# Attention 0's value products and score bias as f32r parts, with the transposed probabilities split on VectorE, more dense products a step, and the shared expert's first load moved ahead of a store

## The chip, the core and the metric

The kernel runs on one core of a Trainium2 chip. TensorE (PE, with its weight loads shown apart as PEld), VectorE (DVE), ScalarE (ACT), GpSimd (POOL) and SyncE (SP) each run their own list of instructions and meet only at semaphores; PE writes to PSUM, and DMA queues move data between DRAM and SBUF and within SBUF. The metric is device microseconds of one execution.

## The reference

Four residual layers follow one another on `x` of 8 x 512 x 256 in f32, with a context of 8 x 64 x 256. The change touches the first layer and the way into the second. The first is a cross attention (scale and layer norm as shown; `Wo` is applied to the input plus the attended values):

```python
queries = x @ Wq.T + bq
keys = content_embeddings @ Wk.T + bk
values = content_embeddings @ Wv.T + bv
scores = jnp.einsum('bqc,bkc->bqk', queries, keys) * scale
attn = jax.nn.softmax(scores, axis=-1)
attended = jnp.einsum('bqk,bkc->bqc', attn, values)
return (x + attended) @ Wo.T + bo
...
x = x + _L0_xattn_ref(_layernorm(x), ctx_1024, ...)
x = x + _L0_ffn_ref(_layernorm(x), ...)
x = x + _L1_xattn_ref(_layernorm(x), ctx_1024, ...)
x = x + _L1_ffn_ref(x, ...)
```

The second layer has one shared expert (GEGLU) and eight experts of which the router picks one a token; the third is another cross attention, the fourth a feed-forward layer with weights and activations quantised to 8 bits.

## The kernel before

All engines' programs are written out by hand; the order in each is the order of the code, and semaphores named in the code tie them. Attention 0 is folded: keys times `Wq` give `score_w` and a bias row `score_b` per batch (64 keys each, `KV`), and values times `Wo` plus `bo` give `value_o`, 64 rows of 256 for each batch. So a batch of 512 rows needs its layer norm, a transpose, the scores, a softmax, and one product of normalised rows with `Wo` and probabilities with `value_o`. The rows and `Wo` are split in f32r parts, high and low (`xnT_hi`, `xnT_lo`, `WoT_hi`, `WoT_lo`, three products for one); the probabilities (`probsT`) and `value_o` are f32, and so is the bias product of one row of ones.

The loop of attention 0 is skewed over its eight batches: step s (from -1 to 8) turns rows and scores batch f = s+1, gives the output of batch b = s, and takes batch h = s-1 through the next layer's norm (`rows_all`), its transpose and the router's product with `Wg_sb`. On PE, in `step` of `attend(0)`, the order is: dense products that keep PE busy (`keep_busy_early`), the transposes of probabilities (`turn_probs`), the transposes of rows (`turn_rows`), the first half of the output (`out_bank(b, 0)`, two tiles of 128 rows), the score bias and scores (L806, L811), one dense product, the transposes of `rows_all` (L831), the second half, and the router's product. On DVE, in its `step`: statistics of the next batch (`first_stats`), `normalise` of batch h (L1337), the addition of the first output half (L1416), the softmax in five instructions with the exponential on ACT between (L1435 to L1459), the second addition, statistics, and in steps -1 to 6 a share of the quantisation of layer four's weights (`quantise_down` of `raw_down` behind steps -1 and 0, `quantise_inner` of `raw_inner` behind 1 to 6; L1368 to L1374 in both). On POOL: the reciprocal roots (L500), the row splits (`split_rows`, L515 and L517) and, behind the rows of batch 0, two splits of the shared expert's weights (`shared_low`, L494).

SP issues the loads, then `place_values(0)` (copies of the folded values from pairs of batches, 128 partitions, to 64 partitions a batch), then ends the setup, at which every engine waits for all others (`end_phase`, "setup_done"). In the loop it stores each batch's transposed rows (`store_rows`, L387) to DRAM, from where the shared expert loads them (`load_rows`, L390). ACT splits the first of them (`sx_hi`, L1105) in step 8 and then copies the turned quantised weights (`copy_quantised`, L1046), which PE's next transposes into the same banks wait for.

## Time and profile before

| | |
|---|---|
| median of 3 runs | 1070.92 us (1069.79 to 1074.74) |
| the profiled execution | 1081.91 us, span 1080.1 us |
| mean granted clock of TensorE | 0.948 of full |
| busy: PE, PEld, DVE, ACT, POOL | 989.3, 789.1, 526.8, 404.1, 453.4 us |
| attention 0, setup included | the first 188 us of the span |

The times of rows are from the start of the span. A granted clock of 1.00 is 2.4 GHz, and 0.50 is 1.2 GHz. A busy share is of the whole span; what a stretch is limited by is read in that stretch.

### The profile page before, as it was taken

Reading aid. Unit: us, or ns where it says so; the run is one execution under the profiler, and the core shown is the slowest. Engines: PE = TensorE matmul, PEld = TensorE weight load, DVE = VectorE, ACT = ScalarE, POOL = GpSimd, SP = SyncE. Lnnn points to the kernel's source line nnn. Section 1 sums busy time; section 2 is a strip of 40 time slices with the busy share of each in tenths; the row PEclk is TensorE's granted clock in tenths of the full one; section 3 lists DMA queues with packets and bytes.
Section 4 is the critical chain, followed back from the end, with each engine's and each line's share of the span. In section 5 each row is a group of like instructions: output and inputs, shape, how many; then the busy total and the mean of one; then the engine's idle time right before and its main releaser. Section 6 shows DMA issues by size and latency. Waiting matters only on the chain.

```text
span 1080.1 us, 18032 instructions
## 1 busy us (share of the span) xinstructions
PE 989.3 (92%) x5514; PEld 789.1 (73%) x5528; DVE 526.8 (49%) x1038; ACT 404.1 (37%) x675; POOL 453.4 (42%) x277
## 2 busy tenths in 40 slices
PE   6899998999999989999999999999999799877764
PEld 3567776788788878888888888888888676632233
DVE  2387762645733432332333232333246458739987
ACT  3433323332233322323233232323223256557585
POOL 3444340277600018360888492771078042115212
PEclk9798987999999999999999999999999979979999
DMA  9560001133300003140244222320032011100028
GB/s 306 164 209 40 40 39 59 39 122 137 130 0 19 19 10 107 54 146 29 68 141 145 103 68 107 116 93 24 20 93 69 1 40 59 60 0 0 1 26 130
DMA packets 49363, 81.93 MB, mean 76 GB/s; under 512 B 5552, under 2 KB 37296, under 8 KB 49328
## 3 DMA queue, kind: packets, MB, share of 16 engines
q0 software_dynamic: 14928, 43.52, 13.0%
q1 hardware_dynamic: 32192, 37.69, 10.7%
q10 hardware_dynamic: 2208, 0.28, 0.2%
q8 instruction: 19, 0.31, 0.1%
q14 instruction: 16, 0.13, 0.0%
HBM read 53.95 MB, written 26.48 MB: 74 GB/s over the span
## 4 chain that ended last, share of the span: by engine, by line
PE 80%; DVE 8%; ACT 5%; issue 4%; DMA 1%; DVEq 0%; SPq 0%; ACTq 0%; POOL 0%; POOLq 0%
PE ps L924 20%; PE ps L885 15%; PE ps L663 12%; PE ps L951 10%; PE ps L896 6%; PE ps L932 3%; PE ps L811 3%; PE ps L654 2%; PE ps L770 2%; PE ps L659 1%; PE ps L939 1%; DVE s_lo L1572 1%; PE ps L806 1%; ACT h_all L1291 1%; ACT sx_hi L1105 1%
## 5 line engine op out<-in xcount | busy, mean ns | idle before, releaser
L486 POOL TENSOR_TENSOR ring<-stage,ones_f 128x2048 fp32r<-128x2048 f32 x27 | 97.8, 3621 | 227.9 <-DVEq L129 112.8
L924 PE MATMUL ps<-ring,x_hi 128*128 x624 | 178.7, 408 | 2.3 <-DVE x_lo L1595 2.3
L885 PE MATMUL ps<-sx_hi,ring 128*128 128x512 f32 x512 | 169.4, 397 | 2.7 <-SPq L129 2.2
L1585 DVE TENSOR_TENSOR hid<-ps,gelu 128x512 f32<-128x512 f32 x78 | 53.9, 691 | 163.7 <-ACT gelu L1217 163.7
L924 PEld LDWEIGHTS ps<-ring,x_hi 128*128 128x128 f32 x624 | 112.6, 190 | 24.8 <-issue 2.9
L488 POOL TENSOR_TENSOR ring<-stage,ring 128x2048 fp32r<-128x2048 f32 x27 | 125.2, 4638 | 2.1
L951 PE MATMUL ps<-ring,hT_hi 128*128 x624 | 116.9, 288 | 1.2 <-DVE hT_lo L1589 1.2
L885 PEld LDWEIGHTS ps<-sx_hi,ring 128*128 128x128 f32 x512 | 96.6, 189 | 23.8 <-SPq L129 2.4
L1217 ACT ACTIVATE gelu<-ps 128x512 f32<-128x512 f32 x78 | 46.6, 597 | 174.7 <-PE ps L924 174.7
L885 PE MATMUL ps<-sx_lo,ring 128*128 128x512 f32 x256 | 101.0, 395 | 0.0
L1589 DVE TENSOR_TENSOR hT_lo<-ps,hT_hi 128x512 fp32r<-128x512 f32 x78 | 53.4, 686 | 95.4 <-ACT hT_hi L1222 95.4
L924 PE MATMUL ps<-ring,x_lo 128*128 x312 | 98.8, 398 | 0.0
L951 PEld LDWEIGHTS ps<-ring,hT_hi 128*128 128x128 f32 x624 | 96.8, 191 | 1.5 <-issue 1.4
L896 PE MATMUL ps<-ring,s_hi 128*128 128x256 f32 x512 | 95.4, 285 | 2.5 <-DVE s_lo L1572 1.8
L1568 DVE TENSOR_TENSOR s_hid<-ps,s_hid 128x512 f32<-128x512 f32 x64 | 44.1, 689 | 98.1 <-PE ps L885 98.1
L500 POOL TENSOR_TENSOR rstd<-var_eps,neg_half 128x4 f32<-128x4 f32 x32 | 33.1, 1035 | 136.8 <-DVE var_eps L1331 134.3
L896 PEld LDWEIGHTS ps<-ring,s_hi 128*128 128x128 f32 x512 | 82.4, 191 | 9.5 <-DVE s_lo L1572 5.7
L951 PE MATMUL ps<-ring,hT_lo 128*128 x312 | 88.2, 283 | 0.0
L1572 DVE TENSOR_TENSOR s_lo<-s_hid,s_hi 128x512 fp32r<-128x512 f32 x64 | 68.5, 1071 | 39.8 <-ACT s_hi L1210 39.8
L1210 ACT CAST s_hi<-s_hid 128x512 fp32r<-128x512 f32 x64 | 39.6, 619 | 110.4 <-DVE s_hid L1568 110.4
L896 PE MATMUL ps<-ring,s_lo 128*128 128x256 f32 x256 | 72.4, 283 | 0.0
L924 PEld LDWEIGHTS ps<-ring,x_lo 128*128 128x128 f32 x312 | 58.9, 189 | 13.9
(252 smaller groups left out, 1772.6 us busy)
## 6 DMA issues: line engine op xcount, KB each, us to landing
stage<-in_L_ffn_W_dram POOLq DMA_DIRECT2D x24, 1024.0 KB, 6.2
rows_dram<-zeros SPq DMA_DIRECT2D x1, 4992.0 KB, 16.2
xb<-rows_dram SPq DMA_DIRECT2D x39, 128.0 KB, 2.0
y_dram<-y_sb SPq DMA_DIRECT2D x39, 128.0 KB, 1.7
rowsT_dram<-xn2T SPq DMA_DIRECT2D x8, 512.0 KB, 2.6
sx<-rowsT_dram SPq DMA_DIRECT2D x8, 512.0 KB, 3.3
out_dram<-x_sb SPq DMA_DIRECT2D x7, 512.0 KB, 3.0
out_dram<-y_q POOLq DMA_DIRECT2D x7, 512.0 KB, 6.0
```

The lines of the kernel that those rows point to most:

```text
L486: pool.tensor_tensor(out=hi, in0=stage[:, n, :], in1=ones_f[:, 0:1].to_broadcast([P, PIECE]), op=ALU.mult).then_inc(sem("hi_split"), 1)
L488: pool.tensor_tensor(out=lo, in0=stage[:, n, :], in1=hi.bitcast(F32), op=ALU.subtract).then_inc(sem("piece_split"), 1)
L663: ins = pe.matmul(dst, lhsT, rhs, start=(n == 0), stop=(n == len(pairs) - 1))
L885: ins = pe.matmul(ps[:, 2 * q + m % 2, :], shared_piece(buf, q, part, k, m * P, P), xs[:, k, :], start=(k == 0 and part == 0 and xs is sx_ ...
L896: ins = pe.matmul(ps[:, 4 + j // 2, (j % 2) * C:(j % 2 + 1) * C], hs[m % 4][:, j * P:(j + 1) * P], shared_piece(buf, 2, part, m, 0, C), st ...
L924: ins = pe.matmul(ps[:, 2 * half + u, :], xs[:, k, :], ring_flat[:, ds(w + at, HALF)], start=(k == 0 and xs is x_hi and part == 0), stop=( ...
L951: ins = pe.matmul(ps[:, 7, 0:C], hs[half][:, m, :], ring_flat[:, ds(w + at, C)], start=(half == 0 and m == 0 and hs is hT_hi and part == 0 ...
L1217: act.activation(gelu[half][:, :], ps[:, 2 * half, :], ACT.Gelu).then_inc(sem(f"gelu{half}"), 1)
L1568: dve.tensor_tensor(out=here, in0=ps[:, 2 + m % 2, :], in1=here, op=ALU.mult).then_inc(sem("s_hid"), 1)
L1572: dve.tensor_tensor(out=s_lo[m % 4][:, :], in0=here, in1=s_hi[m % 4][:, :].bitcast(F32), op=ALU.subtract).then_inc(sem("s_lo"), 1)
L1585: dve.tensor_tensor(out=hid[half][:, :], in0=ps[:, 2 * half + 1, :], in1=gelu[half][:, :], op=ALU.mult).then_inc(sem(f"hid{half}"), 1)
L1589: dve.tensor_tensor(out=hT_lo[half][:, :, :].rearrange("p m t -> p (m t)"), in0=ps[:, 4 + half, :], in1=hT_hi[half][:, :, :].rearrange("p ...
```

## The change

In attention 0 the values and the probabilities become f32r parts. DVE adds the bias to the values, casts them (`pair_hi`) and subtracts (`pair_lo`), now behind the end of setup; SP, also behind it, places both with four DMAs in `value_s`, high parts in partitions 0 to 63, low parts in 64 to 127. The probabilities are normalised twice side by side (`probs_twice`, 2 x 64 columns), so that one transpose gives them in both partition halves; ACT casts that to `pT_hi` on 128 partitions, and DVE subtracts to get `pT_lo` as the first instruction of its step. A tile's value product is then two f32r products: `pT_hi` on 128 rows with high and low values at once, and `pT_lo` on 64 rows with the high values. The score bias has its high part in row 0 and its low part in row 32 of a 33-row f32r operand, the rest zero.

Dense products go from two and one to four and two a step (four at the second place in steps 7 and 8, where one and six stood), and ten new ones stand ahead of PE's end of setup. `zeros` is written at POOL's start, and its store to `rows_dram` needs only that. `diag` moves on DVE from step 1 to step 7. On SP the first `load_rows(0)` goes ahead of the seventh store, and the wait for seven stores goes. POOL's first row split waits for the four placements.

```diff
@@ sync @@
             for odd in range(2):
-                sp.dma_start(value_o[n][:, :, :].rearrange("k (p o) c -> k p o c", o=2)[:, :, odd, :],
-                             value_pair[n][odd * KV:(odd + 1) * KV, :, :]).then_inc(sem(f"values_placed{n}"), 16)
+                for part in (((value_s[0:KV, :, :].bitcast(F32), pair_hi[:, :, :].bitcast(F32)), (value_s[KV:P, :, :].bitcast(F32), pair_lo[:, :, :].bitcast(F32))) if n == 0 else ((value_o1[:, :, :], value_pair[1]),)):
+                    sp.dma_start(part[0].rearrange("k (p o) c -> k p o c", o=2)[:, :, odd, :],
+                                 part[1][odd * KV:(odd + 1) * KV, :, :]).then_inc(sem(f"values_placed{n}"), 16)
+        end_phase(sp, "setup_done")
         place_values(0)
-        end_phase(sp, "setup_done")
         place_values(1)
-        sp.wait_ge(sem("zeros_made"), 1)
+        sp.wait_ge(sem("constants_made"), 1)
...
         store_rows(0)
-        with sp.Fori(1, B - 1) as i:
+        sp.wait_ge(sem("rows_stored"), 16)
+        with sp.Fori(1, B - 2) as i:
             store_rows(i)
         sp.wait_ge(sem("at_scored"), B)
-        sp.wait_ge(sem("rows_stored"), 16 * (B - 1))
         load_rows(0)
+        store_rows(B - 2)
         store_rows(B - 1)
@@ gpsimd @@
+            if isinstance(f, int) and f == 0:
+                pool.wait_ge(sem("values_placed0"), 64)
             apart(pool, ("at_xT", f + 1), (f"at_out{half}", f))
@@ tensor @@
         values_of(0, 6)
+        keep_busy_early(0, 10)
         end_phase(pe, "setup_done")
...
+                    at_least(pe, "at_pT_lo", b + 1)
+                    for tok, dst in tiles:
+                        pe.matmul(dst, pT_hi[:, tok], value_s[:, b, :], start=False, stop=False)
+                        ins = pe.matmul(dst, pT_lo[:, tok], value_s[0:KV, b, :], start=False, stop=(tok.start != 2 * half * P))
...
-                    pe.wait_ge(sem("values_placed0"), 32)
+                    pe.wait_ge(sem("values_placed0"), 64)
...
-                    keep_busy_early(0, 2)
+                    keep_busy_early(0, 4)
...
-                    pe.matmul(ps[:, 2, 0:TB * KV], ones_f[0:1, :], score_b[n][:, ds(f * KV, KV)].unsqueeze(1).to_broadcast([1, TB, KV]),
+                    pe.matmul(ps[:, 2, 0:TB * KV], ones_r[:, :], score_b[n][:, ds(f * KV, KV)].unsqueeze(1).to_broadcast([33, TB, KV]),
...
-                    keep_busy_early(6, 1 if s < B else 6)
+                    keep_busy_early(6, 2 if s < B - 1 else 4)
@@ scalar @@
+                if n == 0:
+                    act.copy(pT_hi[:, :], ps[:, 3, :]).then_inc(sem("at_pT"), 1)
...
                     shared_rows_high(0)
+                    act.wait_ge(sem("rows_zeroed"), 16)
                     for u in range(4):
                         copy_quantised(u)
@@ vector @@
+            if n == 0:
+                link(ins)
+                link(dve.tensor_copy(pair_hi[:, :, :], value_pair[0][:, :, :]))
+                ins = dve.tensor_tensor(out=pair_lo[:, :, :], in0=value_pair[0][:, :, :], in1=pair_hi[:, :, :].bitcast(F32), op=ALU.subtract)
+            ins.then_inc(sem("values_dve"), 1)
...
+        score_bias_low(0, 5, 1)
+        end_phase(dve, "setup_done")
         keep_values(0, 6, bo_row)
-        end_phase(dve, "setup_done")
...
+                if n == 0 and has(b):
+                    at_least(dve, "at_pT", b + 1)
+                    dve.tensor_tensor(out=pT_lo[:, :], in0=ps[0:KV, 3, :], in1=pT_hi[0:KV, :].bitcast(F32), op=ALU.subtract).then_inc(sem("at_pT_lo"), 1)
...
-                if n == 0 and isinstance(s, int) and s == 1:
-                    dve.wait_ge(sem("piece_split"), 3)
+                if n == 0 and isinstance(s, int) and s == 7:
                     dve.wait_ge(sem("down_quant"), KC)
```

DVE, from the end of step -1 into step 0, before: the first quantisation of the down weights (`raw_down`), then the statistics of batch 2 and the first addition of outputs.

```order
L1372 TENSOR_TENSOR raw_down<-raw_down,down_inv 128x704
L1373 TENSOR_SCALAR raw_down<-raw_down 128x704
L1374 TENSOR_SCALAR raw_down<-raw_down 128x704
L1324 BN_STATS stats_64<-x_sb 128x6 x4
L1328 BN_AGGR mv_66<-stats_64 128x2 x4
L1331 TENSOR_SCALAR var_eps_68<-mv_66 128x4
L1416 TENSOR_TENSOR x_sb<-x_sb,ps 128x512
```

The same place of the changed kernel, where `pT_lo` is the low part of batch 0's probabilities.

```order
L1414 TENSOR_TENSOR raw_down<-raw_down,down_inv 128x704
L1415 TENSOR_SCALAR raw_down<-raw_down 128x704
L1416 TENSOR_SCALAR raw_down<-raw_down 128x704
L1465 TENSOR_TENSOR pT_lo<-ps,pT_hi 64x512
L1354 BN_STATS stats_67<-x_sb 128x6 x4
L1358 BN_AGGR mv_69<-stats_67 128x2 x4
L1361 TENSOR_SCALAR var_eps_71<-mv_69 128x4
L1459 TENSOR_TENSOR x_sb<-x_sb,ps 128x512
```

The low part stands behind the quantisation and ahead of the statistics; nothing else moved here.

SP, from the values' placement to the first loads for the shared expert, before: `value_o` takes the placements, `rowsT_dram<-xn2T` is a store of a batch's rows (the second of the three rows is the body of a loop over batches 1 to 6), and `sx<-rowsT_dram` the load.

```order
L375 DMA value_o_94<-value_pair_98 64x4x256 x2
L375 DMA value_o_89<-value_pair_111 64x4x256 x2
L381 DMA rows_dram<-zeros 128x39x256
L387 DMA rowsT_dram<-xn2T 128x1024
...
L387 DMA rowsT_dram<-xn2T 128x1024
...
L390 DMA sx<-rowsT_dram 128x1024
L387 DMA rowsT_dram<-xn2T 128x1024
L390 DMA sx<-rowsT_dram 128x1024
```

The same stretch of the changed kernel; its loop of stores runs over batches 1 to 5.

```order
L382 DMA value_s<-pair_hi 64x4x256
L382 DMA value_s<-pair_lo 64x4x256
L382 DMA value_s<-pair_hi 64x4x256
L382 DMA value_s<-pair_lo 64x4x256
L382 DMA value_o_92<-value_pair_115 64x4x256 x2
L388 DMA rows_dram<-zeros 128x39x256
...
L394 DMA rowsT_dram<-xn2T 128x1024
...
L397 DMA sx<-rowsT_dram 128x1024
L394 DMA rowsT_dram<-xn2T 128x1024 x2
L397 DMA sx<-rowsT_dram 128x1024
```

Two placements became four, and the load passed the seventh store.

PE, in a step of the loop, before: the second tile of the first output half, then bias, scores, dense product and the transposes of `rows_all`.

```order
L663 MATMUL ps<-WoT_lo,xnT_hi 128x256
L663 MATMUL ps<-WoT_hi,xnT_lo 128x256
L663 MATMUL ps<-value_o_94,probsT 128x256
L806 MATMUL ps<-score_b_93,ones_f 128x256
L811 MATMUL ps<-score_w_92,xnT_125 128x64 x8
L659 MATMUL ps<-ones_bf 128x512
L831 MATMUL ps<-ident,rows_all 128x128 x8
```

And in the changed kernel.

```order
L766 MATMUL ps<-WoT_lo,xnT_hi 128x256
L766 MATMUL ps<-WoT_hi,xnT_lo 128x256
L769 MATMUL ps<-value_s,pT_hi 128x256
L770 MATMUL ps<-value_s,pT_lo 128x256
L769 MATMUL ps<-value_s,pT_hi 128x256
L770 MATMUL ps<-value_s,pT_lo 128x256
L827 MATMUL ps<-score_b_96,ones_r 128x256
L832 MATMUL ps<-score_w_95,xnT_130 128x64 x8
L671 MATMUL ps<-ones_bf 128x512 x2
L853 MATMUL ps<-ident,rows_all 128x128 x8
```

Both tiles' value products now stand together at the end of the half, behind the rows' products of both tiles.

## Rows read from the trace of the kernel before

**Rows 1.** The page's chain of work that ended last, shares of the span by engine.

```profile
PE 80%; DVE 8%; ACT 5%; issue 4%; DMA 1%; DVEq 0%; SPq 0%; ACTq 0%; POOL 0%; POOLq 0%
```

**Rows 2.** Stretches, cut at PE's steps; PE, PEld, DVE, ACT, POOL, clock, DMA, GB/s.

```profile
33.81:52.64 18.83, 17.46 (x56) 11.98 (x57) 5.71 (x18) 9.53 (x11) 10.43 (x7) 0.67 0.42 109
52.64:69.83 17.19, 17.19 (x76) 10.15 (x77) 13.04 (x27) 5.16 (x9) 9.27 (x7) 0.90 0.83 266
69.83:83.34 13.51, 13.34 (x91) 10.54 (x90) 12.09 (x38) 5.54 (x9) 6.67 (x7) 1.00 0.34 121
83.34:98.67 15.33, 15.30 (x92) 12.46 (x92) 11.74 (x41) 5.09 (x9) 7.29 (x7) 0.85 0.09 36
...
129.11:142.95 13.84, 13.72 (x91) 10.92 (x91) 12.06 (x39) 5.07 (x9) 7.19 (x7) 0.97 0.10 39
...
158.71:173.70 14.99, 14.28 (x66) 10.40 (x65) 7.12 (x23) 1.77 (x3) 1.83 (x2) 0.66 0.09 35
...
173.70:188.21 14.51, 11.64 (x72) 8.81 (x72) 3.54 (x12) 7.07 (x13) 1.08 (x2) 0.76 0.20 74
```

**Rows 3.** Timeline of PE in one step: start, us, engine, line, tiles, shapes.

```profile
129.11 0.59 PE L659 MATMUL ps<-ones_bf 128*128 128x512 bf16 x2
...
131.14 0.35 PE L663 MATMUL ps<-WoT_hi,xnT_hi 128*128 128x256 f32 x1
...
131.81 0.28 PE L663 MATMUL ps<-WoT_hi,xnT_lo 128*128 128x256 f32 x1
...
132.02 0.70 PE L663 MATMUL ps<-value_o,probsT 64*128 64x256 f32 x2
...
134.18 0.69 PE L806 MATMUL ps<-score_b,ones_f 1*128 1x256 f32 x2
...
140.68 2.42 PE L663 MATMUL ps<-Wg_sb,xn2T 128*128 128x8 f32 x16
```

**Rows 4.** Timeline of DVE in the same step; brackets: idle before it, and releaser.

```profile
130.37 0.69 DVE L1368 TENSOR_REDUCE w_top<-raw_inner 128x2 f32 x1
...
135.33 1.38 DVE L1337 TENSOR_SCALAR rows_all<-x_sb,mv,rstd  x4
...
138.02 0.97 DVE L1351 SCALAR_TENSOR_TENSOR shift<-mv,rstd 128x4 f32<-128x4 f32 x1
...
139.56 0.42 DVE L1459 TENSOR_TENSOR shifted<-shifted,smax 128x256 f32<-128x256 f32 x1
...
140.91 0.69 DVE L1416 TENSOR_TENSOR x_sb<-x_sb,ps 128x512 f32 x1 [0.92 <-PE ps L663]
...
143.75 0.69 DVE L1368 TENSOR_REDUCE w_top<-raw_inner 128x2 f32 x1
```

**Rows 5.** Setup and step 0: timeline, and last a row of DMA issues.

```profile
15.31 4.50 POOL L494 TENSOR_TENSOR ring<-stage,ring 128x2048 fp32r<-128x2048 f32 x1 [10.02 <-ACT ring L1076]
...
18.69 1.16 DVE L1331 TENSOR_SCALAR var_eps<-mv 128x4 f32<-128x4 f32 x1
...
38.48 3.68 PE L811 MATMUL ps<-score_w,xnT 128*128 128x64 f32 x16
...
47.78 9.04 POOL L494 TENSOR_TENSOR ring<-stage,ring 128x2048 fp32r<-128x2048 f32 x2 [5.26 <-ACT ring L1076]
...
53.81 3.76 DVE L1372 TENSOR_TENSOR raw_down<-raw_down,down_inv 128x704 f32<-128x704 f32 x1
...
59.89 5.35 PE L663 MATMUL ps<-keyT,turned_q 128*128 128x512 f32 x8
...
value_o<-value_pair SPq DMA_DIRECT2D x2, 256.0 KB, 3.7
```

**Rows 6.** The tail: chain that ended last (DMA), and timeline of ACT.

```profile
170.05 2.62 DMA rowsT_dram<-xn2T
...
172.74 3.29 DMA sx<-rowsT_dram
...
176.11 1.04 ACT L1105 CAST sx_hi<-sx 128x1024 fp32r<-128x1024 f32 x1 [2.04 <-DMA sx<-rowsT_dram]
```

More of the change, by code:

```diff
@@ L164, in build @@
     ones_f = keep("ones_f", [P, P], F32)
+    ones_r = keep("ones_r", [33, P], F32R)
+    bias_col = keep("bias_col", [P, 5, KC], F32)
     neg_half = keep("neg_half", [P, TB], F32)
+    zeros = nc.alloc_sbuf_tensor_at("zeros", [P, C], F32, offset=top[0])
     gateT = keep("gateT", [P, KC, I2], BF16)
@@ L705, in bias_scores @@
         def bias_scores(n, bank):
-            product(ps[0:1, bank, :], [(bias_col[:, 3 * n, k:k + 1], keyT[n][:, k, :]) for k in range(KC)]).then_inc(sem("scores_ps"), 1)
+            product(ps[0:33, bank, :], [(bias_col[:, 3 * n, k:k + 1].to_broadcast([P, 33]), keyT[n][:, k, :]) for k in range(KC)]).then_inc(sem("scores_ps"), 1)
         def values_of(n, bank):
@@ L739, in out_bank @@
             def out_bank(b, half, odd):
-                apart(pe, ("at_pT", after(n, b + 1)),
+                apart(pe, *([("at_pT", after(n, b + 1))] if n == 1 else []),
                       (f"at_added{half}", after(n, b)))
-                if n == 0:
+                tiles = [(slice(j * P, (j + 1) * P), ps[:, 4 + half, (j % 2) * C:(j % 2 + 1) * C]) for j in range(2 * half, 2 * half + 2)]
+                if n == 1:
+                    value = value_o1[:, ds(b, 1), :].rearrange("p b c -> p (b c)")
+                    for tok, dst in tiles:
+                        ins = product(dst, [(probsT[:, tok], value)])
+                else:
                     at_least(pe, "rows_split", 2 * b + half + 1)
-                for j in range(2 * half, 2 * half + 2):
-                    tok = slice(j * P, (j + 1) * P)
-                    terms = []
-                    if n == 0:
+                    for tok, dst in tiles:
                         for k in range(KC):
                             hi, lo = x_part["hi"][:, k, tok], x_part["lo"][:, k, tok]
-                            terms += [(hi, WoT_hi[:, k, :]), (hi, WoT_lo[:, k, :]), (lo, WoT_hi[:, k, :])]
-                    value = value_o[n][:, ds(b, 1), :].rearrange("p b c -> p (b c)")
-                    ins = product(ps[:, 4 + half, (j % 2) * C:(j % 2 + 1) * C], terms + [(probsT[:, tok], value)])
+                            for n_term, (lhsT, rhs) in enumerate(((hi, WoT_hi), (hi, WoT_lo), (lo, WoT_hi))):
+                                pe.matmul(dst, lhsT, rhs[:, k, :], start=(tok.start == 2 * half * P and k == 0 and n_term == 0), stop=False)
+                    at_least(pe, "at_pT_lo", b + 1)
+                    for tok, dst in tiles:
+                        pe.matmul(dst, pT_hi[:, tok], value_s[:, b, :], start=False, stop=False)
+                        ins = pe.matmul(dst, pT_lo[:, tok], value_s[0:KV, b, :], start=False, stop=(tok.start != 2 * half * P))
                 ins.then_inc(sem(f"at_out{half}"), 1)
@@ L1098, in _ @@
         keep_scores(0, 2)
-        act.copy(score_b[0][:, :], ps[0:1, 5, :]).then_inc(sem("scores_act"), 1)
+        for row in (0, 32):
+            ins = act.copy(score_b[0][row:row + 1, :], ps[row:row + 1, 5, :])
+        ins.then_inc(sem("scores_act"), 1)
         end_phase(act, "setup_done")
@@ L1157, in step @@
                     act.wait_ge(sem("scores_ps"), 3)
-                    act.copy(score_b[1][:, :], ps[0:1, 6, :]).then_inc(sem("scores_act"), 1)
+                    for row in (0, 32):
+                        ins = act.copy(score_b[1][row:row + 1, :], ps[row:row + 1, 6, :])
+                    ins.then_inc(sem("scores_act"), 1)
                 if n == 0 and isinstance(s, int) and s == B:
```

60 lines of the change are left out of this document (41 added, 19 removed).

## The prediction

> **What bounds the kernel now.** I read the page's chain of waits first, then a table of stretches cut at the PE steps of attention 0, then one step instruction by instruction, and last the two ends of the stage. The chain is 80% PE [rows 1], and everything the change touches lies in the first 190 us, so only that stretch is costed. The table [rows 2] cuts it at the pair of dense products that opens a step on PE. Step -1 runs from 33.81 to 52.64, step 0 to 69.83, step 1 to 83.34 (13.51 us); steps 2 to 6 are five steps in the 75.37 us from 83.34 to 158.71, 15.07 each; step 7 takes 14.99, and the part of step 8 ahead of the shared expert 14.51. In the five steps PE is busy all of the time, so PE sets the pace. The reader is to see the granted clock beside it: the step at 129.11 had 0.97 and took 13.84, its neighbour at 83.34 had 0.85 and took 15.33. The clock has two levels, 1.2 and 2.4 GHz; a stretch mean of 0.85 means some microseconds at the lower one.
>
> Beside PE, DVE is nearly as full. In the step at 129.11 its round from one weight quantisation to the next is 130.37 to 143.75, 13.38 us, and only 0.92 us of that is a wait, for PE ahead of the second addition [rows 4]. That number decides how much of a shorter PE step can be had.
>
> **PE's step, part by part, at the full clock.** The two output tiles of a half take 131.14 to 134.18, 1.52 us a tile [rows 3]. The six f32r products in a tile start 0.67 us apart from first to sixth, 0.13 each, 0.8 in all with the sixth; the f32 value product then takes what is left, about 0.75. Two f32r products in its place cost about 0.26, so a tile loses 0.5 and a step with four tiles 2.0. The f32 score bias takes 0.69 in its row at 134.18, part of it under the next products; one f32r product of the same 256 columns costs 0.13, so 0.5 goes. Three more dense products come on top; two take 0.59 in the row, its tail included, so at most 0.9 for three, and I take 0.7. The transposes of probabilities keep their number and their 128 moving columns. Sum: 13.84 - 2.0 - 0.5 + 0.7 = 12.0 us at the full clock.
>
> **DVE's step.** Two things are added: the low part of the probabilities (one PSUM, one SBUF operand, 512 elements; the addition of that shape takes 0.69 [rows 4]) and a normalisation that writes 512 instead of 256 elements, 0.69 for 0.42, so 0.27. DVE's round becomes 13.38 - 0.92 + 0.69 + 0.27 = 13.4. DVE therefore takes over as the bound: PE waits for the low part at the end of its first half, and for the normalised rows, and its clock drops are mostly hidden behind DVE, since 12.0 leaves 1.4 us a step.
>
> Two terms make the ends. The shift row took 0.97 at 138.02 [rows 4], an instruction on 128x4 elements; where GpSimd is not in its way it is done with the exponential's wait, so a round can be 0.3 shorter, 13.1. On the other side, PE now ends its second half before DVE starts the doubled normalisation, so GpSimd's split of the next rows, released by that half, can start first and hold DVE's two SBUF operands for about 1 us: 14.4. I take 13.7, nearer the row. Steps 2 to 6: 5 x 13.7 = 68.5 against 75.4, **-6.9** (ends -9.9 and -3.4). Step 1 gets the same additions and the low part of bias 1 (another 0.69 at most) and has no clock loss to win back [rows 2]: **+0.4**.
>
> **Step 7** has no scores and no quantisation ahead of the next step; it ran at clock 0.66 for 14.99 us [rows 2]. Its chain is now the quantisation of step 6, the low part (0.69), the normalised rows (1.38), their turn, eight products a half, and the router's product (2.42 [rows 3]); I get 11.6, with the diagonal's two small instructions, moved here from step 1, lying under the router's product (cover gone, they cost 0.5). **-3.4** (ends -2 and -4.5).
>
> **The tail.** Now SP stores batch 6 (landing takes 2.62), and only then loads batch 0 for the shared expert (3.29); ScalarE waits for it, 2.04 us idle, splits it at 176.11, and only behind that copies the turned weights that PE waits for [rows 6]. PE is busy 11.64 of 14.51 us there, at clock 0.76 [rows 2]. With the load ahead of the seventh store it needs only the scores' end and the sixth store's issue, so it lands during step 7. The idle 2.9 us go nearly all; and of the busy 11.6 at 0.76, full clock would give back up to 2.8, of which I take half. Sum **-4.3** (ends -2.4 and -5.7). The seventh store, moved behind the load on SP's queue, waits for nothing new: its DMA is issued at the copy of batch 6, as before.
>
> **Setup and step 0** is where the change can lose. The placement of values now waits for the end of setup and for two more DVE instructions, and it is four transfers instead of two. GpSimd's first split waits for all four. Then its two long splits of the shared weights follow, 9.04 us [rows 5]. DVE meanwhile must finish the first quantisation of the down weights, and only behind it, in its order, stands the low part of batch 0, which PE now needs for its first outputs. That quantisation is what GpSimd holds up: the product of two SBUF operands took from 53.81 to 57.57, 0.75 of it behind the end of GpSimd's splits at 47.78 + 9.04, and a scalar instruction on 128x4 elements took 1.16 at 18.69, until just after such a split ended at 15.31 + 4.50 [rows 5]. The ten dense products ahead of the end of setup, at full clock, should hold the clock through step -1, whose mean was 0.67 [rows 2]; so PE and DVE reach this place about 5 us earlier, and gain nothing by it, as GpSimd does not.
>
> When do the values land? Loads kept the DMA engines busy 0.42 of step -1, 7.9 us, so until about 41.7 [rows 2]; a 256 KB placement took 3.7 when the queue was empty [rows 5]. If low and high parts run side by side, all is there at 42; if one after the other, near 45. At 42 the two long splits start before DVE's product, which waits at one end and the scalar steps at the next: quantisation done at 58.7, no earlier than before, where the product ended at 57.57 with the two scalar steps still to come. At 45 DVE gets in between the shorter row splits, done near 56. The low part adds 0.7. From there PE, at the lower clock after its wait, needs its value products and bias (1.2), scores (3.68 at half clock), the keys' product (5.35), the second half (1.9) and bias 1 (1.8) [rows 5]: about 14. So step 0 ends at 70.7 to 73.4, before 69.83: **+2.0** (ends +0.9 and +3.6).
>
> The Trainium skill (SBUF — State Buffer, "Can I just issue two DMAs to hit both halves?") says that transfers to the two partition halves serialise, 6% better than one at most. By that rule the values land near 45 and this term would be +0.9, not +2.0; no row here shows it, since before all placements went to the lower half.
>
> **Sum.** -6.9 + 0.4 - 3.4 - 4.3 + 2.0 = -12.2 us. The profiled execution took 1081.9 (span 1080.1), so 1069.7; its runs have a median of 1070.9, 1% less, so the same difference gives 1059 (1058.7).
>
> **Rivals.**
> - *DVE and GpSimd give it back.* The steps go at 14.4, step 0 at its late end: -12.2 + 3.5 + 1.6 + about 1 in step 7 = -6, 1065. For it: 0.92 us was all DVE had to spare. Against: PE's clock drops move its second half behind DVE's instruction again. Chance 0.2.
> - *The scalar steps of the down quantisation are not held.* Then DVE is through near 54 and step 0 ends about 3 us before 69.83, -17, 1054. Against: the 1.16 us row; but that is 128x4, this 128x704. Chance 0.12. The Trainium skill (SBUF — State Buffer, "Who interferes with whom") counts such scalar instructions among those that block fully against GpSimd, which speaks against this rival; the row at 18.69 agrees with 1.16 us.
> - *Slower: the low part starves PE.* If the low part, queued behind each quantisation, comes so late that PE stands before its last products in every step and spends half of it at the lower clock, a step is 12.0 + 1.4 wait + about 3 = 16.4, over 15.07, +6.7 in five steps; with +3.6 in step 0 and the tail's -4.3, about +6, 1077. It decides where PE stands more than 1.4 us a step and the clock mean falls under 0.8. Against: before, the low clock came with f32 value products and gaps that now go. Chance 0.08.
> - *The load does not come early* (SP is held before it): the tail stays, -8, 1063. Against: the scores end in step 6. Chance 0.05.
>
> My forecast has 0.55. Its own range is 1053 to 1065; eight times in ten, with the first three cases, 1050 to 1068. What a measurement can tell from no change is 0.5%, 5.4 us: faster (under 1065.6) holds the forecast, the third, the last and part of the first rival, 0.76; same 0.15; slower 0.09.
>
> **What would show it.** After: DVE with no wait over 0.5 us in steps 2 to 6 and rounds of 13.1 to 14.4; PE standing ahead of the value products and the turned rows; granted clock over 0.9 in most steps; step 0 with PE idle for 6 to 10 us ahead of its first value products; ScalarE's split of the shared rows directly behind the last output, with no DMA wait. I am wrong if DVE still waits for PE in those steps, if PE's clock is not higher, or if the values land later than 46.

## The result: about 1% slower

| | before | changed |
|---|---|---|
| median of 20 runs | 1074.27 us (1069.79 to 1082.60) | 1089.22 us (1076.81 to 1093.56) |
| ratio of runs | 1 | **1.0098**, 95% interval 1.0070 to 1.0125 |
| profiled execution | 1081.91 us, span 1080.1 | 1093.07 us, span 1091.5 |

The forecast was 1059 us, faster. The runs of the changed kernel lie 17 us apart. The ratio leaves out five executions near 1093 us, and the profiled one is among them; what is read from it below is therefore read again in traces of experiments.

The chain of the changed kernel, beside [rows 1]: PE has gone from 80% to 77%, DVE from 8% to 11%.

```profile
PE 77%; DVE 11%; ACT 5%; issue 4%; DMA 1%; DVEq 1%; PEldq 0%; PEld 0%; POOL 0%; SPq 0%; ACTq 0%; POOLq 0%
```

Stretches of the changed kernel, cut like [rows 2] at PE's dense products (columns: length; busy time of PE, PEld, DVE, ACT, POOL; clock; DMA share; GB/s). They are the end of the setup with step -1, and steps 0, 1, 2, 4, 7 and 8.

```profile
32.15:47.93 15.78, 13.92 (x68) 9.04 (x67) 8.96 (x21) 9.33 (x11) 3.27 (x3) 1.00 0.78 209
47.93:76.87 28.94, 19.41 (x78) 12.71 (x78) 19.46 (x28) 5.26 (x10) 16.98 (x10) 0.71 0.61 195
76.87:94.89 18.02, 15.39 (x93) 12.82 (x93) 14.89 (x40) 6.16 (x10) 6.58 (x7) 0.81 0.08 30
94.89:109.27 14.38, 14.38 (x93) 12.14 (x93) 12.52 (x40) 5.19 (x9) 7.13 (x7) 0.86 0.10 38
...
123.00:140.12 17.12, 15.88 (x94) 13.63 (x94) 11.97 (x39) 5.19 (x9) 6.79 (x7) 0.80 0.08 31
...
174.05:187.95 13.90, 12.30 (x70) 9.93 (x70) 8.11 (x25) 1.78 (x3) 1.83 (x2) 0.85 0.13 53
187.95:201.53 13.58, 13.11 (x69) 10.23 (x70) 3.52 (x13) 7.17 (x13) 1.12 (x3) 0.65 0.10 40
```

The clock mean of step -1 is 1.00 instead of 0.67: the ten dense products do what was forecast (with the dense products alone, in experiment 7, the stretch from 33.81 to 50.00 has 1.00 too). Every term of the forecast's sum came out otherwise. Up to the end of step 0 the kernel is 7.0 us late (76.87 against 69.83), step 1 adds 4.5, steps 2 to 6 take 79.16 instead of 75.37, so 3.8 more, step 7 gives back 1.1 and step 8 0.9: +13.3. The rest of the span gives back 1.9, which makes the 11.4 between the two spans. Steps 4 to 6 of 16.9 to 17.1 us beside steps of 14 are the striking thing. PE in them, by its timeline (start, us, engine, line; brackets: idle before, and who ended it), first the end of a half at full clock in the step at 94.89 (with two weight loads, PEld), then the step at 123.00:

```profile
100.04 0.28 PE L766 MATMUL ps<-WoT_hi,xnT_lo 128*128 128x256 f32 x1
100.16 0.28 PE L769 MATMUL ps<-value_s,pT_hi 128*128 128x256 f32 x1
100.37 0.18 PEld L770 LDWEIGHTS ps<-value_s,pT_lo 64*128 64x128 f32 x1
100.37 0.38 PE L770 MATMUL ps<-value_s,pT_lo 64*128 64x256 f32 x1
100.68 0.19 PEld L769 LDWEIGHTS ps<-value_s,pT_hi 128*128 128x128 f32 x1
100.68 0.38 PE L769 MATMUL ps<-value_s,pT_hi 128*128 128x256 f32 x1
100.99 0.38 PE L770 MATMUL ps<-value_s,pT_lo 64*128 64x256 f32 x1
101.22 0.28 PE L827 MATMUL ps<-score_b,ones_r 33*128 33x256 f32 x1
101.42 2.00 PE L832 MATMUL ps<-score_w,xnT 128*128 128x64 f32 x16
...
127.99 0.39 PE L769 MATMUL ps<-value_s,pT_hi 128*128 128x256 f32 x1 [1.24 <-DVE pT_lo L1465]
...
129.55 3.67 PE L832 MATMUL ps<-score_w,xnT 128*128 128x64 f32 x16
133.01 1.06 PE L671 MATMUL ps<-ones_bf 128*128 128x512 bf16 x2
133.87 1.91 PE L853 MATMUL ps<-ident,rows_all 128*128 128x128 f32 x8
```

Two things are to be seen. The value products start 0.31 us apart, where the f32r products ahead of them start 0.12 apart (100.04, 100.16); their weight loads of 0.18 to 0.19 us start with them, not beside the product before. And in the slow step PE stands 1.24 us for the low part; after that the scores take 3.67 us for 2.00, that is, they run at 1.2 GHz. DVE in the same step:

```profile
127.26 0.68 DVE L1465 TENSOR_TENSOR pT_lo<-ps,pT_hi 64x512 fp32r<-64x512 f32 x1
...
133.26 0.42 DVE L1481 TENSOR_REDUCE smax<-ps 128x4 f32<-128x256 f32 x1 [1.34 <-PE ps L832]
...
138.54 0.69 DVE L1459 TENSOR_TENSOR x_sb<-x_sb,ps 128x512 f32 x1 [2.56 <-PE ps L770]
```

Unlike [rows 4], DVE now waits twice for PE, 3.9 us in all. So each engine waits for the other: PE for the low part, DVE for the scores and outputs that PE then makes at half clock. Step 0, on four engines (beside [rows 5]):

```profile
37.84 0.69 SPq L382 DMA_DIRECT2D value_s<-pair_hi  x1
...
41.06 0.62 SPq L382 DMA_DIRECT2D value_s<-pair_lo  x1
...
45.60 1.04 POOL L529 TENSOR_TENSOR xnT_hi<-xnT,ones_f 128x512 fp32r<-128x512 f32 x1 [4.67 <-DMA value_s<-pair_lo]
...
50.30 9.89 POOL L506 TENSOR_TENSOR ring<-stage,ring 128x2048 fp32r<-128x2048 f32 x2
...
51.12 4.72 DVE L1415 TENSOR_SCALAR raw_down<-raw_down 128x704 f32<-128x704 f32 x1
55.87 4.70 DVE L1416 TENSOR_SCALAR raw_down<-raw_down 128x704 f32<-128x704 f32 x1
60.49 0.67 DVE L1465 TENSOR_TENSOR pT_lo<-ps,pT_hi 64x512 fp32r<-64x512 f32 x1
...
61.22 0.58 PE L769 MATMUL ps<-value_s,pT_hi 128*128 128x256 f32 x1 [9.52 <-DVE pT_lo L1465]
```

SP issues the four placements one behind the other, from 37.84 to 41.06, and each lands 4.3 to 5.3 us behind its issue; so the values are there at 45.60. But the two scalar steps of the down weights take 4.7 us each, one beside each of GpSimd's two long splits, and PE stands 9.52 us. In the tail (beside [rows 6]) the load is early, and PE is slow:

```profile
187.95 6.26 PE L693 MATMUL ps<-ident,raw_inner 128*128 128x128 f32 x24
...
188.22 1.05 ACT L1129 CAST sx_hi<-sx 128x1024 fp32r<-128x1024 f32 x1
```

ScalarE's split of the shared rows has no wait ahead of it any more; the 24 transposes on PE beside it run at half clock (0.26 us each, where the first 12 in experiment 7's row take 0.15).

### The profile page after: what moved, and what is told of

Read it like the earlier page. It is cut to its first block, busy times and chain, and to the rows that moved or that the text cites. A ratio compares the mean times of both kernels' runs of the same rounds, so it can differ in the third digit from the quotient of the medians.

```text
span 1091.5 us, 18086 instructions
## 1 busy us (share of the span) xinstructions
PE 984.3 (90%) x5546; PEld 793.7 (73%) x5547; DVE 544.6 (50%) x1050; ACT 405.9 (37%) x677; POOL 455.7 (42%) x280
## 4 chain that ended last, share of the span: by engine, by line
PE 77%; DVE 11%; ACT 5%; issue 4%; DMA 1%; DVEq 1%; PEldq 0%; PEld 0%; POOL 0%; SPq 0%; ACTq 0%; POOLq 0%
PE ps L946 20%; PE ps L907 15%; PE ps L973 10%; PE ps L918 6%; PE ps L675 6%; PE ps L832 4%; PE ps L954 3%; PE ps L666 2%; PE ps L766 1%; PE ps L853 1%; PE ps L791 1%; PE ps L671 1%; DVE stats L1354 1%; PE ps L770 1%; PE ps L961 1%
## 5 line engine op out<-in xcount | busy, mean ns | idle before, releaser
L1623 DVE TENSOR_TENSOR s_lo<-s_hid,s_hi 128x512 fp32r<-128x512 f32 x64 | 66.2, 1035 | 39.8 <-ACT s_hi L1240 39.8
L946 PEld LDWEIGHTS ps<-ring,x_lo 128*128 128x128 f32 x312 | 59.1, 190 | 14.1
```

The source lines that it names most:

```text
L946: ins = pe.matmul(ps[:, 2 * half + u, :], xs[:, k, :], ring_flat[:, ds(w + at, HALF)], start=(k == 0 and xs is x_hi and part == 0), stop=( ...
L1623: dve.tensor_tensor(out=s_lo[m % 4][:, :], in0=here, in1=s_hi[m % 4][:, :].bitcast(F32), op=ALU.subtract).then_inc(sem("s_lo"), 1)
```

## The experiments

Theory A: a value product on 64 rows between products on 128 shows each weight load. Theory B: the low part on DVE makes PE wait, and PE's clock falls behind the wait (called theory E where the clock alone is meant). Theory C: step 0 is lost to GpSimd's hold on DVE. Theory D is on the tail. Ratios are to the kernel before, run on the same chip. The experiments ran on several chips, on which the kernel before had medians of 1072.8 to 1078.8 us, so a difference between two experiments is better taken from their ratios than from their medians.

**1. Equal rows.** The low part on all 128 partitions; its product then adds the low values' share too.

```diff
-    pT_lo = here("pT_lo", [KV, SEQ], F32R)
+    pT_lo = here("pT_lo", [P, SEQ], F32R)
...
-    dve.tensor_tensor(out=pT_lo[:, :], in0=ps[0:KV, 3, :], in1=pT_hi[0:KV, :].bitcast(F32), op=ALU.subtract).then_inc(sem("at_pT_lo"), 1)
+    dve.tensor_tensor(out=pT_lo[:, :], in0=ps[:, 3, :], in1=pT_hi[:, :].bitcast(F32), op=ALU.subtract).then_inc(sem("at_pT_lo"), 1)
...
-    ins = pe.matmul(dst, pT_lo[:, tok], value_s[0:KV, b, :], start=False, stop=(tok.start != 2 * half * P))
+    ins = pe.matmul(dst, pT_lo[:, tok], value_s[:, b, :], start=False, stop=(tok.start != 2 * half * P))
```

> The low part of the probabilities is made on all 128 partitions and its product takes high and low values like the first one's, so that every product of a half has 128 active rows; DVE's subtraction writes 128x512 instead of 64x512. Theory A (changing the number of active rows between products shows each weight load: 0.31 us from start to start in the changed kernel at full clock, where f32r products of equal rows start 0.12 to 0.13 apart): the starts of the value products go to 0.13 to 0.2, a half's four from 1.3 to 0.6 us, and as the first half's stand in the chain from the low part to the scores, steps 1 to 7 shorten by 0.7 to 1.4 us each: 5 to 10 us less than the changed kernel, ratio to before 1.000 to 1.005. Theory B (the loss is the low part's late place on DVE alone): the starts may close up, but PE only waits longer for DVE; within 2 us of the changed kernel, ratio about 1.010.

Measured: **1.0009** (0.9973 to 1.0046), median 1074.6 us, 14.6 below the changed kernel's, or 0.9% by the ratios. PE at the end of a half, and the step after a wait:

```profile
106.59 0.28 PE L769 MATMUL ps<-value_s,pT_hi 128*128 128x256 f32 x1
106.70 0.28 PE L770 MATMUL ps<-value_s,pT_lo 128*128 128x256 f32 x1
106.82 0.28 PE L769 MATMUL ps<-value_s,pT_hi 128*128 128x256 f32 x1
...
107.06 1.88 PE L675 MATMUL ps<-Wg_sb,xn2T 128*128 128x8 f32 x16
...
114.25 0.39 PE L769 MATMUL ps<-value_s,pT_hi 128*128 128x256 f32 x1 [1.69 <-DVE pT_lo L1465]
```

The starts close up to 0.12, and a half's four products take 0.47 us where they took 1.1. Theory A is shown: the change of rows is what spreads the products. What is left is a wait of 1.69 us for the low part, and steps that hold or lose the clock; three of its stretches, steps 4, 6 and 7:

```profile
108.80:122.18 13.38, 11.69 (x93) 10.32 (x93) 12.54 (x40) 5.07 (x10) 7.02 (x7) 1.00 0.10 39
...
135.41:151.61 16.20, 14.69 (x94) 13.31 (x94) 10.24 (x31) 3.34 (x6) 5.99 (x6) 0.79 0.14 47
151.61:162.22 10.61, 8.82 (x70) 7.71 (x70) 7.62 (x25) 1.78 (x3) 2.03 (x2) 1.00 0.24 93
```

With the clock a step is 13.4 us, as forecast for DVE's round; without it, 16.2.

**2. The quantisation behind the low part.** `quantise_inner` of each step moved behind the next step's `pT_lo`, in the changed kernel.

> In the changed kernel each quantisation of the inner weights moves from the end of its DVE step to behind the next step's low part; nothing else changes. Theory B (the low part behind the quantisation starves PE and drops its clock in steps 2 to 7): the low part is ready about 2.5 us earlier, PE's value products follow its rows' products without the idle 1 to 2 us, the steps of 17.0 us at the half clock go, and the steps come to 14 to 15: 6 to 12 us less than the changed kernel, ratio 0.999 to 1.004. Theory A (the products' row change): PE's first half moves, but DVE's round is the same instructions, and only 1 to 3 us are won, ratio 1.007 to 1.009. Theory C (the loss is made in steps 0 and 1 by GpSimd's hold on the first down quantisation): less than 2 us, ratio 1.008 to 1.010.

Measured: 1.0122 (1.0065 to 1.0178), 1087.2 us, no gain; theory B's numbers missed. One step of it:

```profile
104.22 0.68 DVE L1465 TENSOR_TENSOR pT_lo<-ps,pT_hi 64x512 fp32r<-64x512 f32 x1 [0.81 <-ACT pT_hi L1145]
...
111.07 1.97 PE L853 MATMUL ps<-ident,rows_all 128*128 128x128 f32 x8 [1.68 <-DVE rows_all L1367]
```

The low part no longer waits for DVE, DVE waits for it; but the normalised rows, now behind the quantisation, come late by as much, and PE stands 1.68 us there. The wait moved: with DVE's round as full as this, its order picked the place of the wait and did not remove it.

**3. No low part at all.** DVE's subtraction and its products are left out, and with them the low part of the probabilities from the result.

```diff
-    at_least(pe, "at_pT_lo", b + 1)
+    at_least(pe, "at_pT", b + 1)
...
-    pe.matmul(dst, pT_hi[:, tok], value_s[:, b, :], start=False, stop=False)
-    ins = pe.matmul(dst, pT_lo[:, tok], value_s[0:KV, b, :], start=False, stop=(tok.start != 2 * half * P))
+    ins = pe.matmul(dst, pT_hi[:, tok], value_s[:, b, :], start=False, stop=(tok.start != 2 * half * P))
...
-    at_least(dve, "at_pT", b + 1)
-    dve.tensor_tensor(out=pT_lo[:, :], in0=ps[0:KV, 3, :], in1=pT_hi[0:KV, :].bitcast(F32), op=ALU.subtract).then_inc(sem("at_pT_lo"), 1)
```

> The changed kernel without the low part of the probabilities, which is left out of the result: no subtraction on DVE, one product of 128 rows a tile; PE waits for the high part instead. Theory B (the low part behind the quantisation starves PE): beside the first experiment, where PE stood 0.97 and 1.85 us before its value products for it, each of steps 1 to 7 loses 0.7 to 1.9 us: 5 to 13 us below the first experiment's 1074.6, ratio 0.988 to 0.996. Theory A alone (with equal rows the low part costs nothing more): within 2 us of 1074.6, ratio 0.999 to 1.002.

Measured: **0.9846** (0.9800 to 0.9892), 1058.6 us, 16 below experiment 1. The second additions of its batches 2 to 4 start at 92.15, 104.67 and 118.43: rounds of 12.5 and, with a wait of 0.78 us for PE, 13.8. So the low part costs DVE at most 0.9 us a round beside experiment 1's 13.4, an estimate of some 6 us in seven steps; the other 10 come from elsewhere, and this run does not show from where.

**4. The low part on GpSimd.** With the equal rows of experiment 1, ScalarE copies the turned probabilities to SBUF beside its cast, and GpSimd subtracts at the head of its step.

```diff
+    act.copy(p_full[:, :], ps[:, 3, :])
     act.copy(pT_hi[:, :], ps[:, 3, :]).then_inc(sem("at_pT"), 1)
...
+    pool.tensor_tensor(out=pT_lo[:, :], in0=p_full[:, :], in1=pT_hi[:, :].bitcast(F32), op=ALU.subtract).then_inc(sem("at_pT_lo"), 1)
```

> The changed kernel with equal rows and with the low part taken from DVE to GpSimd: ScalarE copies the turned probabilities to SBUF as well, and GpSimd, which waits for nothing else then, subtracts; the computation is that of the first experiment. Theory B (the low part is dear because it is queued on DVE, behind the quantisation, and lengthens DVE's round): DVE's round loses 0.7 us, PE has its low part about 2 us after the probabilities are turned, the clock holds, and the time is near that without a low part, 1058 to 1064, ratio 0.985 to 0.991. Rival (the low part is dear on any engine: GpSimd's subtraction of two SBUF operands holds DVE's instructions beside it, and the copy ahead of it takes 0.7 us more): 1068 to 1075, ratio 0.996 to 1.001.

Measured: 1.0019 (0.9989 to 1.0049), 1075.7 us. One step:

```profile
109.77 1.28 POOL L537 TENSOR_TENSOR pT_lo<-p_full,pT_hi 128x512 fp32r<-128x512 f32 x1
...
109.96 1.64 DVE L1419 TENSOR_TENSOR raw_inner<-raw_inner,inner_inv 128x512 f32 x1
...
111.11 0.39 PE L773 MATMUL ps<-value_s,pT_hi 128*128 128x256 f32 x1 [0.37 <-POOL pT_lo L537]
```

PE waits only 0.37 us, but DVE's product beside GpSimd's subtraction takes 1.64 us for 0.69, so DVE's round stays at 13.4. Batch 0's low part stood behind GpSimd's two long splits here, and its second addition came at 74.75; with the splits moved behind it:

> The low part on GpSimd, as in the experiment of that name, but with GpSimd's two long splits of the shared weights moved behind the low part of batch 0, which stood behind them there (its first step ended with the second addition at 74.75, against 63.80 with the low part on DVE). Theory B (off DVE the low part is cheap): the steps were 13.4 to 14 us already, step 0 gets up to 10 us back: 1064 to 1068, ratio 0.992 to 0.996. Rival (GpSimd's subtraction holds DVE's quantisation, 1.64 for 0.69 us, so that DVE's round stays at 13.4 and only step 0 shifts, with the splits now in front of the next rows): 1072 to 1077, ratio 0.999 to 1.004.

Measured: **0.9901** (0.9871 to 0.9931), 1065.5 us, and the addition at 65.42. So with the low part on GpSimd and step 0 freed the kernel is about 1% faster than experiment 1; DVE's round did not get shorter, PE's wait did. How much of the 1% is step 0 alone is not shown: no run has equal rows and the low part on DVE with step 0 freed and nothing else moved (experiment 6). With both down quantisations moved behind step 7 instead:

> The experiment with the low part on GpSimd, and both quantisations of the down weights behind step 7 as well. If the down weights still stand in the way of step 0 and 1 (GpSimd's splits held the scalar steps 0.7 us each at least): 1 to 5 us below the run without it, ratio 0.981 to 0.989. If step 7 and the tail give it back: within 1 us of it.

Measured: 1.0032 (1.0003 to 1.0061), 1077.9 us. No gain; step 0 keeps its low part behind the splits.

**5. Dense products in the wait.** Six of them where PE stands, on top of experiment 1 and on the changed kernel as it is.

```diff
+    if half == 0 and (not isinstance(b, int) or b >= 2):
+        at_least(pe, "route_xT", b - 1)
+        keep_busy_early(6, 6)
     at_least(pe, "at_pT_lo", b + 1)
```

> The first experiment (equal rows), with six dense products more on PE where it stands before the first half's value products, from batch 2 on; at full clock they take 1.3 us, about the 0.97 to 1.85 us that PE waited there for the low part. Theory E (with DVE setting a round of 13.4 us, what still separates the first experiment's 1074.6 from the forecast is PE's clock, which falls after such waits and makes single steps of 15.8 to 16): the granted clock holds, nearly all steps take 13.3 to 13.5, and the time is 1062 to 1067, ratio 0.989 to 0.994. Rival (the products stand in the chain from the low part to the scores when DVE is early, and clock is not what is missing): the same as the first experiment or up to 6 us more, ratio 1.000 to 1.006.

Measured: **0.9883** (0.9841 to 0.9925), 1063.4 us: 11 us less than experiment 1, 1.3% by the ratios, by work that computes nothing. Its profiled execution is its slowest, 1069.8 us: step 0 is lost there as in the changed kernel, PE standing 9.05 us for the low part.

> The changed kernel as it is, low part on 64 rows, with the same six dense products where PE stands before the first half's value products. Theory E (the steps of 17 us are steps whose scores and transposes ran at the lower clock after the wait for the low part): the clock holds in most of steps 2 to 7, they take 14 to 14.5, and 8 to 14 us go: 1076 to 1082, ratio 1.002 to 1.007. Theory A alone (the value products' own 0.7 us a half are the loss, and the clock follows from them): the dense products lie under the wait or add their time, 1088 to 1095, ratio 1.010 to 1.016.

Measured: 1.0016 (0.9974 to 1.0059), 1075.8 us, 13.4 below the changed kernel, or 0.8% by the ratios. In its trace steps 3 to 6 take 13.7 to 14.1 us at clock 1.00, where the changed kernel's steps 4 to 6 took 16.9 to 17.1 at 0.80. Both as the clock theory has it: the wait itself costs PE little, what it costs is the 1.2 GHz behind it. Fewer dense products at the two old places, on experiment 1:

> The first experiment with the dense products of a step at the counts of before (two and one; one and six in steps 7 and 8); the ten in the setup stay. If they only cover time in which PE waits for DVE, PE's waits grow by what is taken out, 0.9 us a step, and its clock falls more often: 2 to 8 us more than the first experiment, ratio 1.003 to 1.008. If those ahead of the transposes of the normalised rows stand in the path from the scores to the second half of the output: 0.2 to 0.6 us a step less, 2 to 4 us below it, ratio 0.997 to 0.999.

Measured: 0.9993 (0.9958 to 1.0028), 1073.7 us, neither; at those places the one or two products a step more or fewer make no difference that can be measured, in the wait six do.

**6. Step 0.** Both down quantisations behind step 7, in the changed kernel and on experiment 1:

> In the changed kernel both quantisations of the down weights move from behind steps -1 and 0 on DVE to behind step 7, ahead of the diagonal. Theory C (the first one, held through both of GpSimd's long splits, keeps the low part of batch 0 from PE for 9.5 us): batch 0's low part follows its turned probabilities near 50 instead of 60.5, PE's idle 9.5 us at its first value products shrink to 1 or 2, and the second addition of step 1 comes 7 to 10 us earlier than in the changed kernel; the tail gives back up to 3 us as PE's last transposes wait for the weights. Time 5 to 9 us less than the changed kernel, ratio 1.001 to 1.005. If PE is bound there by the values' placement at 45.6 or by the clock after it: 2 to 4 us earlier, ratio 1.007.

Measured: 1.0101 (1.0042 to 1.0160), median 1083.7 us, so theory C's numbers missed, though the second addition of batch 0 came at 62.77, not 75.14.

> The equal rows of the first experiment and the late down weights of the third together. If both losses are real and lie one behind the other (steps 1 to 7; step 0), the gains add: 14.6 and about 5 us off the changed kernel, 1069 to 1071, ratio 0.994 to 0.997. If the hold of GpSimd on the down weights strikes only when the splits of the shared weights meet the scalar steps, which they did not in the first experiment's trace (1.25 and 1.48 us instead of 4.72 and 4.70), it adds 0 to 2 us only: 1073 to 1075, ratio 0.998 to 1.001.

Measured: 1.0003 (0.9972 to 1.0035), 1075.5 us: no gain. Its tail shows what the place costs; the split of the shared rows has to wait behind the late weights:

```profile
171.25 0.88 DVE L1410 TENSOR_REDUCE w_top<-raw_down 128x1 f32<-128x704 f32 x1
...
176.35 1.22 DVE L1447 TENSOR_TENSOR sx_lo<-sx,sx_hi 128x1024 fp32r<-128x1024 f32 x1
```

In experiment 1, without that move, that split started at 166.40, 5.7 us behind the last addition, where it is 11.2 here. Batch 0's addition came at 63.80 there, for the down weights' scalar steps took 1.25 and 1.48 us: DVE had begun that quantisation 1.7 us earlier than in the changed kernel's trace, and its scalar steps met GpSimd's short splits. So GpSimd was made to wait, in the changed kernel:

```diff
     if isinstance(s, int) and s == -1:
+        pool.wait_ge(sem("at_pT_lo"), 1)
         shared_low(1, 1)
```

> The changed kernel with only that wait on GpSimd: its long splits begin behind the low part of batch 0. Theory C: no execution loses the 9.5 us of PE's wait in step 0; the runs over 1090 go, those at 1077 to 1088 stay, and the median comes to 1080 to 1085, ratio 1.006 to 1.010. Rival (step 0's loss is taken back by the steps behind it, which are locked to the clock): as the changed kernel, 1088 to 1090, ratio about 1.012.

Measured: **1.0061** (1.0027 to 1.0094), 1084.4 us (1075.99 to 1088.43): none of 12 executions near 1093, where the changed kernel had five of 20.

```profile
50.80 0.53 DVE L1416 TENSOR_SCALAR raw_down<-raw_down 128x704 f32<-128x704 f32 x1
51.36 0.53 DVE L1417 TENSOR_SCALAR raw_down<-raw_down 128x704 f32<-128x704 f32 x1
51.80 0.68 DVE L1466 TENSOR_TENSOR pT_lo<-ps,pT_hi 64x512 fp32r<-64x512 f32 x1
52.55 8.99 POOL L506 TENSOR_TENSOR ring<-stage,ring 128x2048 fp32r<-128x2048 f32 x2 [2.54 <-DVE pT_lo L1466]
```

DVE reaches the down weights as late as in the changed kernel, and its scalar steps take 0.53 us each. Its steps 5 and 6 still take 17.0 and 17.3 us at clock 0.80 and 0.78, so the 17 us steps are no matter of one execution.

**7. The rest of the change.** SP's order alone; the dense products alone; both; and both with the f32r bias, each on the kernel before.

> The kernel before, with SP's order alone of the changed one: the shared expert's first load ahead of the seventh store. Theory D (the load is hidden by it, and the tail's 2.9 us without PE work go): step 8 up to the shared expert takes 11.6 to 12.5 instead of 14.5 us; 2 to 4.3 us less than before, ratio 0.996 to 0.998. Rival: the transposes of the quantised weights that follow run at the half clock for want of work before them (15.7 against 16.2 in the changed kernel), so the load's 2.9 us bring 0.5: ratio 0.9995.

Measured: 0.9966 (0.9933 to 0.9999), 1070.8 us. Its step 8, where [rows 6] had the wait:

```profile
162.84 1.84 PE L682 MATMUL ps<-ident,raw_inner 128*128 128x128 f32 x12
...
164.95 3.15 PE L682 MATMUL ps<-ident,raw_inner 128*128 128x128 f32 x12 [0.26 <-ACT gateT L1047]
...
176.02 0.47 PE L886 MATMUL ps<-sx_hi,ring 128*128 128x512 f32 x1 [0.47 <-ACT logits L1190]
```

13.2 us instead of 14.5, with part of the transposes still at half clock.

> The kernel before with the dense products of the changed one alone: ten at the end of the setup, four and two a step, four at the second place in steps 7 and 8. If PE sets the pace there and the products cost what they take: +0.7 us in 8 steps, 5 to 6 us more, ratio 1.005. If they pay by the clock: the 13.65 us at the lower clock from 32.75 on go, and so do some of the later stretches: 2 to 6 us less, ratio 0.994 to 0.998.

Measured: 0.9946 (0.9917 to 0.9975), 1069.5 us.

> The kernel before with the early load and the dense products of the changed one, and nothing else of it. If the two gains lie in different places (the tail; the setup and the steps), they add: ratio 0.990 to 0.992. If both only lift the clock in the tail: ratio 0.994 to 0.996.

Measured: 0.9955 (0.9921 to 0.9989), 1070.8 us; the two do not add.

> The kernel before with every part of the change but that of the values and probabilities: the score bias as f32r parts, the dense products, the early load. By the prediction's term for the bias (0.5 us a step of PE's time, in 8 steps) 2 to 4 us below the run with dense products and load alone, ratio 0.986 to 0.989; if PE's bias product lay beside a wait for DVE: the same as that run. In either case it is clearly below the changed kernel, if the values' part is what made that slower.

Measured: 0.9964 (0.9927 to 1.0001), 1072.8 us. The bias brings nothing that can be measured. All of the change but the values is 0.36% faster than before, at the edge of its interval; the values' part makes it slower.

**8. The three losses mended together**: equal rows, dense products in the wait, GpSimd's wait.

> Equal rows and the dense products in PE's wait, and GpSimd's two long splits wait for the low part of batch 0, so that DVE's first quantisation of the down weights can't fall under them. Theory C (which of the two comes first is a race; where the splits win, as in the changed kernel's trace and the dense-in-wait run's, DVE's two scalar steps take 4.7 us each, PE stands 9 us and step 0 ends 7 to 9 us later; the dense-in-wait runs went from 1061.1 to 1069.8): the late runs go, 1059 to 1063, ratio 0.984 to 0.988, all runs within about 6 us. Rival (the splits, now up to 2 us later, hold the next row splits and the statistics of batch 2 instead): 1063 to 1066, ratio 0.988 to 0.991.

Measured: **0.9869** (0.9835 to 0.9903), 1062.7 us (1061.44 to 1065.03), with nothing left out of the result. Its steps 3, 7 and 8 (4 and 5, of 13.37 and 13.24 us, are like 3):

```profile
95.59:109.05 13.46, 12.93 (x100) 10.82 (x100) 12.42 (x40) 5.09 (x10) 6.97 (x7) 1.00 0.11 42
...
148.62:159.23 10.61, 10.13 (x76) 8.21 (x76) 7.61 (x25) 1.79 (x3) 2.03 (x2) 1.00 0.26 100
159.23:168.93 9.70, 8.97 (x70) 7.49 (x70) 4.13 (x15) 7.00 (x13) 1.11 (x3) 1.00 0.14 56
```

The clock is 1.00 in every one of them, and the executions lie within 3.6 us of each other. The gain is of the size that was forecast (1059 for 1070.9, 0.989), but it took equal rows, six more dense products a step and one more wait.

## Why the prediction was wrong

**"Two f32r products in its place cost about 0.26."** This step failed first. At full clock a half's four value products took 1.1 us instead of 0.52 ([rows 3] had about 1.5 for two f32 ones), so a step wins some 0.8 us there and not 2.0. In experiment 5's run on the changed kernel PE works through steps of 13.82 to 13.88 us at clock 1.00, with 1.4 us of added dense products in them: an estimate of 12.5 for PE's step, where I had 12.0, which leaves 0.9 us to DVE's 13.4 and not 1.4. I took the spacing of products that all have 128 active rows for products that change between 128 and 64. The Trainium skill (TensorE: Matmul & The Clock Gate, "Part 3: Packing small matmuls — row/col tiling") says in its list of what overlaps that a weight load overlaps running products only where their row groups differ, though its text on the mechanism allows it for the background weight buffer as well. Against that list the measurement decides: with equal rows the starts are 0.12 us apart, so the load lies beside the product before, with changing rows 0.31.

**"Its clock drops are mostly hidden behind DVE, since 12.0 leaves 1.4 us a step."** This failed as well, partly through the first. In the step at 123.00 scores, dense products and transposes take 6.64 us for the 3.68 (2.00, 0.59 and 1.09) of experiment 1 at full clock: 2.96 us lost, on the path from low part to second addition. Even where PE is busy for only 11.7 us of a step at full clock, in experiment 1, a step at clock 0.79 takes 16.2. My rival "the low part starves PE" put a step at 16.4, for waits of more than 1.4 us; steps 4 to 6 took 16.9 to 17.1 at clock 0.80, after waits of 1.04 to 1.24 us. In three of five steps that rival happened, at shorter waits than it named, and I gave it 0.08. The length of the wait alone does not decide: in experiment 1 step 4 kept 1.00 with a wait of 1.69 us, and step 6 fell to 0.79 with one of 1.51.

**DVE's round of 13.4 to 13.7** was right: 13.2 to 13.5 in experiments 1 and 8, wherever PE kept its clock in steps 3 to 5. Steps 2 to 6 at **-6.9** came out +3.8, since PE did not keep it.

**Step 0 at +2.0** came out +7.0. The values landed at 45.60, near the 45 that I had for transfers one after the other, and I had said that this case would be the cheap one, +0.9. That the landing fits is luck: SP issued the last placement only at 41.06, and it landed 4.5 us later. By the Trainium skill (SBUF — State Buffer, "Can I just issue two DMAs to hit both halves?") transfers to the two halves serialise; these rows don't decide that, as the spaced issues explain the landing. What I did not see is that DVE and GpSimd then start within 2 us of each other. If DVE comes first its scalar steps take 0.5 to 1.5 us each, if GpSimd does, 4.7 each, and the second hold I had ruled out at that landing. The Trainium skill (SBUF — State Buffer, "Who interferes with whom") says that the one that issues first holds the shared ports for its whole instruction; the rows agree, GpSimd's splits begin at 50.30 and end at 55.46 and 60.19, DVE's scalar steps, begun later, end at 55.84 and 60.57. Taking the race away lowered the median by 4.8 us, and the executions, 17 us apart, came to lie 12 apart; by the ratios it is 0.4%, with intervals that overlap, so the trace shows the cause better than the time does. **Step 1 at +0.4** came out +4.5: a wait of 1.29 us for the low part, then clock 0.81.

**Step 7 at -3.4** and **the tail at -4.3** came out -1.1 and -0.9. The load came early, as forecast; its place was taken by transposes at half clock. Experiment 8 has 10.6 and 9.7 us there, -4.4 and -4.8: the terms were right for a PE that keeps its clock. **The bias at 0.5 a step** brought nothing that can be measured (experiment 7: 0.9964 beside 0.9955).

So three of five terms stood on PE's clock staying up. Of what I named as signs, DVE waits for PE (1.34 and 2.56 us) and the clock is at 0.90 or below in steps 1 to 8: both said "wrong". Two others came as named, PE idle for 6 to 10 us in step 0 (9.52) and ScalarE's split without a DMA wait; neither tells whether the clock holds. What stays open is why some waits of 1.7 us leave the clock alone and others of 1.0 bring it down; no run here separates what PE did just before them.

## What to carry over

When two engines run at nearly the same round, a small wait is priced by what the clock does behind it: put dense products into the wait itself, where they cost nothing here. Keep the number of active rows equal through a run of products. And where two engines meet on shared ports, look for who starts first, and fix the order with a wait if a microsecond decides it.

## Not expected of the hardware

A change between 128 and 64 active rows costs 0.2 us a product, more than the product itself. Whether DVE starts one quantisation 1.7 us earlier or later decides whether PE stands 1.8 or 9.5 us. And 1.4 us a step of products that nobody reads made the kernel 11 us faster.
